# Own orders for the first two and the last two steps of a software-pipelined attention and recurrence kernel

## The edit

The one order is split. The steps s = 1 to 14 keep theirs (`steady`). The first two steps and the last two each get one hand-written order per engine, in which their pieces are interleaved. The queries of the first pair are formed on VectorE instead of GpSimd. The weights are loaded, rounded and split in three parts (gate and hidden; soma; output and temporal), each with its own semaphores. Eight copies of shifted rows go from VectorE to ScalarE. The scores, probabilities and attention of the second pair use `recP` in place of `attP`. In step 15 GpSimd adds both channel halves of all products but those of j = 1, 2, 3, whose second half VectorE collects in `attP`. The temporal gate, output and norm of the last pair are worked by sequence (`_rows`, with `b` the sequence) and in `attP`, and the last store is split in two.

```diff
+        PARTS = [0, 2 * CT * D + CT * P, 3 * CT * D + CT * P, WC]
         Wg = packed(0, 2 * CT, D)
-        Ws = packed(2 * CT * D, CT, D)
-        Wo = packed(3 * CT * D, CT, D)
-        Wn1 = packed(4 * CT * D, CT, P)
-        Wt = packed(4 * CT * D + CT * P, CT, D)
+        Wn1 = packed(2 * CT * D, CT, P)
+        Ws = packed(PARTS[1], CT, D)
+        Wo = packed(PARTS[2], CT, D)
+        Wt = packed(PARTS[2] + CT * D, CT, D)
...
-        raw = once[:, 0:WC]
+        raw = [once[:, PARTS[0]:PARTS[1]], once[:, PARTS[1]:PARTS[2]], acc[:, 1].rearrange("p t n -> p (t n)")]
...
+            def load_weights(i):
+                sp.dma_start(raw[i], weights[:, PARTS[i]:PARTS[i + 1]]).then_inc(w_in[i], 16)
+            load_kn(0)
+            load_weights(0)
+            load_xn(0)
+            sp.dma_start(Wn2[:, :], wn2).then_inc(wn2_in, 16)
+            load_weights(1)
             sp.wait_ge(c_biasrow, 1)
             sp.dma_start(bias_d.rearrange("q b s -> (q b) s"), biasR).then_inc(bias_out, 16)
-            load_kn(0)
-            load_xn(0)
-            sp.dma_start(raw, weights).then_inc(w_in, 16)
-            sp.dma_start(Wn2[:, :], wn2).then_inc(wn2_in, 16)
+            load_weights(2)
...
+            sp.wait_ge(score_ps, 2)
+            load_xT(1)
+            sp.wait_ge(bias_out, 16)
+            load_bias(1)
+            load_kT(1)
+            sp.wait_ge(knl_pool, 1)
+            load_kn(1)
+            sp.wait_ge(x2_dv, 4)
+            load_xn(1)
             load_next(0)
...
+            final = (PAIRS + 1) % 2
+            for b in range(NB):
+                sp.wait_ge(y_dv, (PAIRS - 1) * 4 + 2 * (b + 1))
+                sp.dma_start(out[PAIRS - 1][:, b], y[:, final, b]).then_inc(y_out[final], 16)
...
-            pool.wait_ge(c_first, 1)
-            queries(0)
-            keys_low(0)
...
-                    T = CT if a else CT // 2
+                    T = CT // 2 if not a and j in HALVES else CT
...
+                def root_rows(b):
+                    need(pool, var_act, s + b)
+                    need(pool, y_dv, (s - 1) * 4)
+                    at = slice(b * ST, (b + 1) * ST)
+                    pool.tensor_tensor(rstd[:, at], varE[:, at], negHalf[:, at], ALU.pow).then_inc(rstd_pool, 1)
...
+            def shifted_rows():
+                act.wait_ge(c_rev, 2)
+                for c in range(CS):
+                    part, m, start = slice(c % REP * NT, (c % REP + 1) * NT), c // REP, SLOTS[c] * CH or P
+                    act.copy(before[part, m, :], rev[part, S - start:S - start + P]).then_inc(c_before, 1)
...
+            def weights_high(i):
+                act.wait_ge(w_in[i], 16)
+                if i == 0:
+                    act.wait_ge(c_wg, 2)
+                if i == 2:
+                    act.wait_ge(c_wo, CT)
+                act.copy(WH[:, PARTS[i]:PARTS[i + 1]], raw[i]).then_inc(w_high[i], 1)
...
+                def sum_high_rows(b):
+                    need(act, o_ps, (s - 1) * 2)
+                    need(act, sum_dv, (s - 1) * 2 + b + 1)
+                    act.copy(tailh[:, :, of(b)], acc[:, pa, :, of(b)]).then_inc(acch_sb, 1)
+                def tanh_rows(b):
+                    need(act, tg_ps, (s - 1) * 2 + b + 1)
+                    for e in range(CT):
+                        v = attP[:, b, e * S:(e + 1) * S]
+                        ins = act.activation(v, v, ACT.Tanh, bias=btC[:, e:e + 1], scale=0.5)
+                    ins.then_inc(tg_act, 1)
...
+                scoreP = recP if r and not z else attP
...
-                        if not r:
-                            pe.wait_ge(c_biasrow, 1)
-                        need(pe, q_pool, s + 2)
+                        if r:
+                            need(pe, q_pool, s + 1)
+                        else:
+                            pe.wait_ge(q_first, CT)
                         need(pe, kT_in, (s + 2) * 16)
-                    if r and b == 0:
+                    if b == 0 and r and not z:
+                        pe.wait_ge(c_leave, 1)
+                        pe.wait_ge(c_wrep, 1)
+                    elif b == 0 and r:
                         need(pe, thM_sb, s + 1)
                         need(pe, ms_dv, (s + 1) * 2)
-                    elif r:
+                    elif r and z:
                         need(pe, mN_sb, s + 1)
                     for t in range(ST):
                         for k in range(CT):
-                            ins = pe.matmul(attP[:, b, t * S:(t + 1) * S], qT[:, k, b, t * P:(t + 1) * P],
+                            ins = pe.matmul(scoreP[:, b, t * S:(t + 1) * S], qT[:, k, b, t * P:(t + 1) * P],
                                             kT[:, k, b, :], start=(k == 0), stop=(k == CT - 1))
                     ins.then_inc(score_ps, 1)
...
+                def temporal_rows(b):
+                    need(pe, accl_dv, (s - 1) * 2 + b + 1)
+                    for e in range(CT):
+                        for k in range(CT):
+                            ins = thrice(attP[:, b, e * S:(e + 1) * S], blocks(Wt, k, e),
+                                         (tailh[:, k, of(b)], taill[:, k, of(b)]), k == 0, k == CT - 1)
+                    ins.then_inc(tg_ps, 1)
+                def output_rows(b):
+                    need(pe, sgl_dv, (s - 1) * 2 + b + 1)
+                    for t in range(ST):
+                        at = slice(b * S + t * P, b * S + (t + 1) * P)
+                        for k in range(CT):
+                            ins = thrice(attP[:, b, t * D:(t + 1) * D], (tailh[:, k, at], taill[:, k, at]),
+                                         [w[:, k, :] for w in Wo], k == 0, k == CT - 1)
+                    ins.then_inc(o_ps, 1)
...
+            first, second = stages(*phase(-1)), stages(*phase(0))
+            first_bias()
+            bias_rows()
+            first.scores(0)
+            first.scores(1)
+            turn_wrep()
+            first.turn_prob(0)
+            first.turn_prob(1)
+            first.attend(0)
+            first.attend(1)
+            turn_leave()
+            first.turn_x2(0)
+            first.turn_x2(1)
+            second.scores(0)
+            second.scores(1)
+            first.hidden()
+            first.gate_sums(0)
+            second.turn_prob(0)
+            first.mods()
+            second.turn_prob(1)
+            first.gate_sums(1)
+            second.near_unit(0)
+            second.near_unit(1)
+            second.attend(0)
+            second.attend(1)
+            first.turn_mods()
+            second.soma_sums(0)
+            second.near_unit(2)
+            second.near_unit(3)
+            second.soma_sums(1)
+            second.near_unit(4)
+            second.turn_x2(0)
+            second.near_unit(5)
+            second.near_unit(6)
+            second.turn_gated(0)
+            second.near_unit(7)
+            second.turn_gated(1)
+            second.near_unit(8)
+            second.near_unit(9)
+            second.turn_x2(1)
+            second.near_unit(10)
+            second.states(0, 0)
+            second.near_unit(11)
+            second.states(0, 1)
+            second.near_unit(12)
+            second.states(1, 0)
+            second.near_unit(13)
+            second.near_unit(14)
+            second.gate_sums(0)
+            second.hidden()
+            second.near_unit(15)
+            second.near_unit(16)
+            second.states(1, 1)
+            second.near_unit(17)
+            second.gate_sums(1)
+            second.near_unit(18)
+            second.near_unit(19)
+            second.mods()
+            second.far(0)
+            second.near_unit(20)
+            second.near_unit(21)
+            second.far(1)
+            second.near_unit(22)
+            second.turn_mods()
+            second.near_unit(23)
+            pe.wait_ge(w_low[2], 1)
...
+            last, final = stages(*phase(PAIRS - 1)), stages(*phase(PAIRS))
+            last.near_unit(0)
+            last.near_unit(1)
+            last.soma_sums(0)
+            last.near_unit(2)
+            last.near_unit(3)
+            last.soma_sums(1)
+            last.near_unit(4)
+            last.near_unit(5)
+            last.turn_gated(0)
+            last.near_unit(6)
+            last.turn_gated(1)
+            last.near_unit(7)
+            last.near_unit(8)
+            last.states(0, 0)
+            last.near_unit(9)
+            last.near_unit(10)
+            last.states(0, 1)
+            last.near_unit(11)
+            last.near_unit(12)
+            last.temporal(0)
+            last.near_unit(13)
+            last.near_unit(14)
+            last.states(1, 0)
+            last.near_unit(15)
+            last.states(1, 1)
+            last.near_unit(16)
+            last.near_unit(17)
+            last.temporal(1)
+            last.near_unit(18)
+            last.near_unit(19)
+            last.far(0)
+            last.near_unit(20)
+            last.near_unit(21)
+            last.far(1)
```

(239 more changed lines are left out.)

810 lines of the change are left out of this document (488 added, 322 removed).

## The program it belongs to

```
bias = braak_embed[braak_stages][..., None]
q = query + bias
attn = softmax(einsum('bsd,btd->bst', q, key))
x = x + einsum('bst,btd->bsd', attn, value)
...
ctx = causal_ema(x, tau_ctx)
wg = sigmoid(einsum('btc,ec->bte', concatenate([x, ctx]), Wg) + bg)
gated = x * wg
h1 = gelu(einsum('btc,hc->bth', x, Wn1) + bn1)
mod = 0.5 + sigmoid(einsum('bth,dh->btd', h1, Wn2) + bn2)
traces = vmap(lambda tau, m: causal_ema(gated * m[..., None], tau))(tau_raws, moveaxis(mod, -1, 0))
temporal = einsum('dbtc,dc->btc', traces, softmax(blend, axis=0))
gate = sigmoid(einsum('btc,ec->bte', temporal, Wtemp) + btemp)
soma = gelu(einsum('btc,ec->bte', x, Wsoma) + bsoma)
out = einsum('btc,ec->bte', soma * gate, Wout)
x = x + (out - mu) / sqrt(var + 1e-05) * gamma + beta
```

## Baseline

| what | before |
|---|---|
| median of 3 runs | 683.69 us (683.36 to 683.71) |
| the profiled execution: its time, its span | 683.86 us, 682.1 us |
| PE (TensorE) busy | 638.5 us (94%) |
| DVE (VectorE) busy | 545.7 us (80%) |
| POOL (GpSimd) busy | 456.7 us (67%) |
| ACT (ScalarE) busy | 327.8 us (48%) |
| chain that ended last: PE, DVE, ACT, issue | 83%, 8%, 4%, 4% |

### One profiled run, no edit

How to read it: one execution, slowest core, us unless ns; L and a number is a source line. 1 busy time by engine, 2 the same in 40 slices (tenths; PEclk the granted TensorE clock), 3 DMA queues, 4 the chain that set the end, 5 groups by cost and what they waited for, 6 DMA issues and landing times.

```text
span 682.1 us, 11881 instructions
## 1 busy us (share of the span) xinstructions
PE 638.5 (94%) x3658; PEld 556.2 (82%) x3658; DVE 545.7 (80%) x1064; ACT 327.8 (48%) x696; POOL 456.7 (67%) x333
## 2 busy tenths in 40 slices
PE   5388999999999999999999999999999999999973
PEld 3367889898888889898888889898888889898763
DVE  7796678797878788797888889697887879788963
ACT  2744373653545473553646464553546364452402
POOL 3145858587786858588786858688685858667530
PEclk9887999999999999999999999999999999999967
DMA  7311122212212221301312220311312220000000
GB/s 262 109 57 52 62 79 81 89 34 80 89 62 77 92 77 59 108 32 64 105 62 77 92 77 37 108 55 62 108 62 77 92 78 32 31 1 32 1 31 31
DMA packets 14494, 48.00 MB, mean 70 GB/s; under 512 B 1890, under 2 KB 2056, under 8 KB 14344
## 3 DMA queue, kind: packets, MB, share of 16 engines
q1 hardware_dynamic: 14472, 47.73, 20.6%
HBM read 39.30 MB, written 8.42 MB: 70 GB/s over the span
## 4 chain that ended last, share of the span: by engine, by line
PE 83%; DVE 8%; ACT 4%; issue 4%; DMA 0%; POOLq 0%; DVEq 0%; SPq 0%; POOL 0%
PE nearP L665 11%; PE tailP L638 11%; PE tailP L639 10%; PE tailP L640 10%; PE attP L686 7%; PE recP L780 7%; PE attP L638 3%; PE attP L639 3%; PE attP L640 3%; PE attP L710 3%; PE recP L827 3%; PE attP L839 2%; PE recP L826 2%; PE recP L830 2%; DVE taill L1092 2%
## 5 line engine op out<-in xcount | busy, mean ns | idle before, releaser
L360 POOL TENSOR_TENSOR acc<-acc,prod 128x384 f32<-128x384 f32 (+14 forms) x240 | 289.5, 1206 | 55.8 <-DVE prod L1027 41.9
L1027 DVE TENSOR_TENSOR prod<-nearP,gT 128x384 f32<-128x384 f32 (+9 forms) x352 | 177.0, 515 | 13.9 <-PE nearP L665 13.1
L665 PE MATMUL nearP<-ms,near 128*128 128x256 f32 (+4 forms) x512 | 152.8, 374 | 8.2 <-DVE acc L1027 4.3
L665 PEld LDWEIGHTS nearP<-ms,near 128*128 128x128 f32 x512 | 86.0, 191 | 25.8 <-issue 13.1
L333 POOL TENSOR_TENSOR xT<-bias,xT 128x1024 f32<-128x1024 f32 x16 | 38.4, 2397 | 97.4 <-DMA bias<-bias_rows 92.2
L638 PE MATMUL tailP<-x2h,WH 128*128 128x512 f32 x192 | 77.5, 404 | 0.0
L639 PE MATMUL tailP<-x2h,WL 128*128 128x512 f32 x192 | 77.1, 402 | 0.0
L640 PE MATMUL tailP<-x2l,WH 128*128 128x512 f32 x192 | 76.9, 401 | 0.0
L686 PE MATMUL attP<-kT,xT 128*128 128x256 f32 x256 | 63.8, 394 | 3.2 <-POOL xT L333 3.2
L1192 DVE TENSOR_TENSOR_SCAN tailP<-alphaX,tailP 128x256 f32<-128x256 f32 x64 | 40.6, 680 | 30.1 <-PE tailP L640 30.1
L541 ACT ACTIVATE prob<-tailP 128x256 f32<-128x256 f32 x64 | 23.9, 379 | 82.5 <-PE tailP L640 82.5
(11 more groups left out here) (142 smaller groups left out, 1597.6 us busy)
## 6 DMA issues: line engine op xcount, KB each, us to landing
xT<-in_x_chn SPq DMA_DIRECT2D x16, 512.0 KB, 3.3
kT<-in_f_chn SPq DMA_DIRECT2D x16, 512.0 KB, 5.3
kn<-in_f_pos SPq DMA_DIRECT2D x16, 512.0 KB, 3.6
xn<-in_x_pos SPq DMA_DIRECT2D x16, 512.0 KB, 3.2
out<-y SPq DMA_DIRECT2D x16, 512.0 KB, 2.9
bias<-bias_rows SPq DMA_DIRECT2D x15, 256.0 KB, 4.6
prod<-in_weights SPq DMA_DIRECT2D x1, 1408.0 KB, 7.4
gamma_beta<-in_rows SPq DMA_DIRECT2D x1, 256.0 KB, 7.2
```

The costliest lines, as they stand in the source:

```text
L360: pool.tensor_tensor(d, d, src, ALU.add).then_inc(near_pool, 1)
L665: ins = pe.matmul(p[:, at:at + CHN * k], near[:, j, t * P:(t + 1) * P], ms[:, pr, :].rearrange("p (c k) -> p c k", k=CH)[:, :, 0:k], start ...
L1027: dve.tensor_tensor(dst, src, gv, ALU.mult).then_inc(near_dv, 1)
```

## Measured

The kernel now needs 3.5% less time.

The kernel after takes 659.35 us (median of four executions, 657.99 to 661.01), the kernel before 683.7 us: a ratio of 0.9649, 95% interval 0.9637 to 0.9662. That is 24.3 us less. The profiled execution took 659.06 us, its span is 657.3 us.

The account below looks back on a forecast made before the run. VectorE's work was taken to limit the start and set the pace up to 656.9 us, before a serial last tail. From 683.7 us, 11 at the start and 10 at the end gave 662.7; predicted 662.5 us, range 655 to 670.

Parts of the forecast that it names:

- The start: First two steps, up to the third pair's scores: 11 us less, from three terms of 4, 4 and 3 us.
- earlier hidden sums: First step: hidden sums wait only for their own part of the weights and start earlier, about 4 us.
- scores and probabilities moved into waits: First two steps: the second pair's scores and probabilities fill TensorE's waits, 4 us.
- shorter waits of the products: First two steps: less waiting for products, 3 us.
- VectorE bounds the start: First two steps: VectorE's own work, some 65 us, keeps the gain from being much more than 11 us.
- Step 15: Near the end, up to 656.9 us: VectorE's half additions, about 6 us in all, nearly all go to idle GpSimd.
- The last tail: After 656.93 us: by sequence, one half's elementwise work hides behind the other's matmuls, about 4 us of 25.
- The other side: Both ends: GpSimd's full-width additions and TensorE's in-order waits hold back more than they free, about 686 us; slower 0.04.

## Looking back

### Why the prediction was right, and where its terms were not

The prediction forecast 662.5 us, range 655 to 670, from 683.7 us. Measured were 659.35 us. Direction, size and the places were right; the terms of its sum were not, and their errors partly cancelled.

**Main cause.** The second pair's attention is worked while the first pair's hidden layer and gate are, instead of behind them. With that piece alone put back behind the gate, the kernel took 672.85 us, 13.5 us more, and the start was 88.5 us long. That price has two halves: a chain through four engines, and nearly 7 us of products at half speed, since TensorE then waits 4.12 us before the first pair's hidden products (an estimate from the spacing of equal products). Beside it stand the weights in parts (prepared in one go, the start is 2.9 us longer, a part of it half speed too), the additions moved to GpSimd (2.5 us more with them back on VectorE), the last tail by sequence (2.8 us more when worked by pair), and some 3 us of pair 14's finish moved out of step 15, read from the traces alone. TensorE's clock is the second cause: the kernel before with nothing but idle products put into TensorE's waits took 674.07 us, 9.4 us less than the kernel before. From that kernel to the kernel after it is another 14.7 us, which are the new orders': by the traces 8.2 us at the start, 5.5 us in step 15 and 1.2 us at the end. The prices of the pieces overlap with the clock and with each other, so that they come near 24.3 us together is chance: the start with the attention put back is 1.3 us longer than the start of the kernel before.

**The start, predicted 11 us, measured 12.5 us.** The prediction split this into 4 us for earlier hidden sums, 4 us for scores and probabilities moved into waits, and 3 us for shorter waits of the products. The hidden sums did start 7.3 us earlier, at 27.57 instead of 34.91 us, but preparing the weights in one go again cost only 2.9 us at the end of the start, and 2.3 us of the delay on the way was the first attention at half speed. The mis-sized term is the second: put back, the attention costs 13.8 us at the start by the trace, not 4 us. The prediction counted only scores and probabilities moved into waits, and nothing for the clock. On the path the attention is a chain: scores, minimum on VectorE, exponentials on ScalarE, transposes, rounding, low part, attention, 15.4 us from 38.32 to 53.73 us in the run that put it back, in which TensorE first waits 3.47 and 1.52 us and then runs at half speed. That the start came out near 11 us all the same, with one term at a third of its size and the clock left out, is in part luck.

**VectorE bounds the start.** The prediction said so, as the reason why the start can't give much more than 11 us. The trace fits: from 20 to 60 us of the kernel after VectorE is busy 9.0 to 10.0 of every 10 us, with TensorE at 6.6 to 9.7. But busy is not all work. Four low parts of the near operands take 1.96 us each there instead of 0.47 us, beside GpSimd's additions, and they stand in the chain that ended last. That is some 6 us (an estimate, four times the difference), so the bound as such is argued and not shown: no run gave VectorE less to do there.

**Step 15, predicted 6 us, measured 5.6 us.** Right in size and wrong in cause. The prediction took all 6 us of VectorE's half additions as the gain. With them back on VectorE the kernel took 661.85 us, and step 15 grew from 23.4 to 25.8 us only. When VectorE gets faster GpSimd sets the end: its additions run from 624.73 to 638.79 us nearly without a gap, and VectorE waits 1.98 us for the last. So moving them gave 2.4 us. The remaining 3.2 us agree with the 3.04 us of VectorE's scaling and finish of pair 14, which the new order works in the waits of the last tail. That step of the sum was wrong in its cause: the moved scaling and finish were in the diff and stood in no term. No run tried them by themselves.

**The last tail, predicted 4 us, measured 6.7 us.** The mechanism named, one sequence's elementwise work behind the other's products, is worth 2.7 us in the trace of the kernel that worked the tail by pair again (21.2 against 18.5 us). The larger effect is one that the prediction left out although its table showed it, a granted clock of 0.64 to 0.67 from 650 us on. Filling the waits of the kernel before, with its order unchanged, shortened this end from 25.2 to 19.7 us. In the kernel before, the second of VectorE's last sums also waits 2.32 us for the far products, which run last and at half speed. In the kernel after, these are done earlier, TensorE works at the outputs of pair 14 until the last sums begin, waits 2.60 us, and its temporal products run at 1.00 instead of 0.55. From the first output product on, the end is 10.0 us instead of 12.1 us long, and 10.6 us in the kernel before with filled waits. What the norm by sequence and the split store have of that was not tried by itself. Beyond the clock, all of the new order gives 1.2 us here (19.7 to 18.5 us), less than the 4 us of the prediction.

**The clock, not in the sum: 9.4 us.** The traces show the rule at both ends. In the kernel before, TensorE had waited 6.70 us when the hidden products began, and the first of them were 0.43 us apart instead of 0.23 us; it had waited 1.96 us when the last near products of step 15 began, and the clock was 0.50 from there to the end of the far products. Where products filled the same waits, the clock was 1.00 throughout the first step. That is the gate that the Trainium skill describes on its page TensorE: Matmul & The Clock Gate, section "What's actually happening": idle time halves the clock, and work releases it. The trace agrees, with 0.50 and 1.00 (1.2 and 2.4 GHz) as the levels. The length of a wait alone does not settle the clock in these traces: near products behind 1.96 us ran at half speed, temporal products behind 2.60 us at full speed. The same section says that the same kernel can have more or fewer of its products slow from run to run. The kernel with the last tail worked by pair shows such a difference: three executions took 661.90 to 662.22 us at a mean clock of 0.991, the fourth 669.37 us at 0.978. The 3 us between the fastest and the slowest execution of the kernel after fit it (657.99 us at 0.992, 661.01 us at 0.988); no trace of the slowest was kept. The kernel with the weights in one go is another case: a wait of 2.62 instead of 2.60 us, then a clock of 0.66 in the temporal products and 1.6 us more. There all four executions have 0.983 to 0.985, and why is open.

**The other side.** The strongest way to a slower kernel was that GpSimd's wider additions and TensorE's waits in fixed order hold both ends back, for 686 us. GpSimd did become the limit of step 15, so the mechanism was real. It was smaller than the work that it relieved, by the 2.5 us that putting the additions back on VectorE cost.

### What to carry to other kernels

Look at the first and last steps of a software-pipelined kernel by themselves: flags that switch pieces off leave an order that was made for full steps, and a chain through four engines stands open in it. Price such a chain by its length from first to last instruction, the waits of one engine for another included, and not by the products in it. Then price TensorE's clock as a term of its own, from the granted clock of the stretch and the spacing of equal products at both levels, and when work moves from one engine to another, add up the receiver's chain to see how much of the saving counts.

### What the runs showed of the hardware

Filling TensorE's waits with products that nobody reads made the kernel before 9.4 us faster (ratio 0.9863), with its clock at 0.996 instead of 0.971. Twice as many made it slower than with none, 688.08 us.

In the kernel after, four low parts of the near operands take 7.59 us on VectorE while GpSimd adds without pause, 1.96 us each (their records overlap a little); the median of the sixteen such instructions is 474 ns.

```profile
51.31 7.65 POOL L369 TENSOR_TENSOR acc<-acc,prod 128x896 f32<-128x896 f32 x4
51.64 7.59 DVE L1437 SCALAR_TENSOR_TENSOR near<-wrep,y,near 128x256 fp32r<-128x256 f32 x4
```

Four additions and four VectorE instructions fill the same 7.6 us, as if each waited for one of the other. VectorE's product that starts at 51.24 us, just before, reads one operand from PSUM and overlaps the first addition; it takes its usual 0.48 us for 128x320. The Trainium skill, on its page SBUF — State Buffer, section "SBUF: two separate sides", says that GpSimd and VectorE share a pair of ports, which whoever starts first holds for the whole instruction, when the VectorE instruction reads two operands from SBUF and GpSimd's reads SBUF too. These VectorE instructions read `wrep` and `near` there, and the additions `acc` and `prod`; the trace agrees. TensorE stood idle for 3.31 us behind these four, and its clock was 0.83 from 60 to 70 us. No run moved these four instructions.
